# Fewer transposed products in the scan, and ScalarE's first activations of the next image in another order

**Profiler page.** How to read it: one execution, slowest core, us unless ns; L and a number is a source line. 1 busy time by engine, 2 the same in 40 slices (tenths; PEclk the granted TensorE clock), 3 DMA queues, 4 the chain that set the end, 5 groups by cost and what they waited for, 6 DMA issues and landing times.

```text
span 26274.3 us, 387148 instructions
## 1 busy us (share of the span) xinstructions
PE 24252.3 (92%) x96864; PEld 13557.9 (52%) x96864; DVE 24337.4 (93%) x17193; ACT 22766.6 (87%) x52523; POOL 20551.8 (78%) x11796
## 2 busy tenths in 40 slices
PE   8999999999999999999989999999999999999998
PEld 4555555555555555555545555555555555555555
DVE  8999999999999999999989999999999999999999
ACT  8888988889888988889878898888998888988888
POOL 7777977788777977779767887777987777977778
PEclk9999999999999999999999999999999999999999
DMA  4444544445444544445444554444544444544444
GB/s 155 132 134 132 170 133 133 134 144 158 132 134 133 163 140 132 136 133 169 129 124 142 157 160 143 145 144 143 164 151 143 145 143 142 172 143 144 144 143 148
DMA packets 1419236, 3790.06 MB, mean 144 GB/s; under 512 B 205888, under 2 KB 206016, under 8 KB 1416384
## 3 DMA queue, kind: packets, MB, share of 16 engines
q1 hardware_dynamic: 1416768, 3762.72, 46.0%
HBM read 3686.39 MB, written 47.19 MB: 142 GB/s over the span
## 4 chain that ended last, share of the span: by engine, by line
PE 15%; issue 13%; DVE 12%; ACT 8%; POOL 2%; DMA 1%; DVEq 0%; ACTq 0%; SPq 0%; POOLq 0%
PE ps L813 6%; DVE arena L1486 5%; DVE ps L1481 5%; ACT arena L1233 3%; PE ps L781 2%; ACT arena L1167 2%; POOL arena L1630 1%; PE ps L691 1%; PE ps L801 1%; PE ps L653 1%; PE ps L818 1%; PE ps L819 1%; DMA arena<-c_rows 1%; PE ps L638 1%; PE ps L823 1%
## 5 line engine op out<-in xcount | busy, mean ns | idle before, releaser
L1630 POOL TENSOR_TENSOR arena<-arena 128x768 f32<-128x768 f32 x9216 | 16572.7, 1825 | 1456.8 <-DVE arena L1486 1157.4
L813 PE MATMUL ps<-arena,consts 128*128 128x384 f32 x36864 | 13643.2, 493 | 239.5 <-ACT arena L1267 189.1
L1486 DVE TENSOR_TENSOR_SCAN arena<-arena,carry,ps 128x768 f32<-128x768 f32 x6144 | 10910.5, 1805 | 428.6 <-PE ps L781 259.2
L1167 ACT ACTIVATE arena<-arena,An 128x768 f32<-128x768 f32 x9216 | 8448.1, 930 | 549.4 <-POOL arena L1630 538.1
L813 PEld LDWEIGHTS ps<-arena,consts 128*128 128x128 f32 x36864 | 6316.9, 191 | 3962.8 <-issue 458.6
L1486 DVE TENSOR_TENSOR_SCAN arena<-arena,ps 128x768 f32<-128x768 f32 x3072 | 5287.5, 1746 | 400.5 <-PE ps L781 293.6
L1481 DVE TENSOR_TENSOR ps<-ps,arena 128x768 f32<-128x768 f32 x5216 | 4921.2, 943 | 304.4 <-PE ps L801 299.7
L1233 ACT ACTIVATE arena<-arena 128x64 f32<-128x64 f32 (+1 forms) x14976 | 4266.3, 367 | 457.1 <-PE ps L781 436.0
L781 PE MATMUL ps<-consts,arena 128*128 128x128 f32 x24000 | 3384.7, 277 | 989.3 <-DVE arena L1486 769.0
L1233 ACT ACTIVATE arena<-arena,bT 128x64 f32<-128x64 f32 (+1 forms) x14592 | 4170.0, 368 | 96.8 <-PE ps L781 75.9
L781 PEld LDWEIGHTS ps<-consts,arena 128*128 128x128 f32 x24000 | 2752.8, 142 | 2815.3 <-issue 1591.9
(11 more groups left out here) (183 smaller groups left out, 19135.0 us busy)
## 6 DMA issues: line engine op xcount, KB each, us to landing
arena<-c_rows SPq DMA_DIRECT2D x6144, 384.0 KB, 3.8
arena<-c_rows SPq DMA_DIRECT2D x6144, 192.0 KB, 3.6
arena<-x SPq DMA_DIRECT2D x32, 864.0 KB, 7.2
arena<-arena SPq DMA_DIRECT2D x384, 72.0 KB, 2.7
arena<-mid SPq DMA_DIRECT2D x32, 864.0 KB, 6.7
c_rows<-arena SPq DMA_DIRECT2D x96, 192.0 KB, 3.2
mid<-arena SPq DMA_DIRECT2D x16, 864.0 KB, 3.9
out<-arena SPq DMA_DIRECT2D x16, 864.0 KB, 3.9
```

The source lines that it names most:

```text
L813: mm = pe.matmul(y_part[:, h, :], ident, hC[it % NH][:, h * SEG:(h + 1) * SEG], start=(n == 0), stop=(n == NS - 1))
L1167: act.activation(state_at[it % NW], delta[g % 2], ACT.Exp, scale=An[:, slot(s) * NS + n:slot(s) * NS + n + 1]).then_inc(sem["da_ready"], 1)
L1486: dve.tensor_tensor_scan(a[:, ::back], a[:, ::back], slots[it % 2][:, ::back], 0.0 if k == 0 else carry[:, n:n + 1], ALU.mult, ALU.add).th ...
L1630: pool.tensor_tensor(hC[it % NH], state_at[it % NW], Csb[b], ALU.mult).then_inc(sem["hc_ready"], 1)
```

**Old kernel.**

| | before |
|---|---|
| profiled execution's own time, us | 26276.13 |
| span of its profile, us | 26274.3 |
| VectorE (DVE) busy, us | 24337.4 (93%) |
| TensorE (PE) busy, us | 24252.3 (92%) |
| ScalarE (ACT) busy, us | 22766.6 (87%) |
| GpSimd (POOL) busy, us | 20551.8 (78%) |
| granted TensorE clock, share of full | 0.981 |

**Reference program.**

```python
xc = silu(depthwise_conv(xc, conv_w, conv_b, 1))
xs = cross_scan(xc)                    # by rows, by columns, and both reversed
dbl = einsum('bkdl,kcd->bkcl', xs, x_proj_w)
dts, Bm, Cm = split(dbl)
delta = softplus(einsum('bkrl,kdr->bkdl', dts, dt_proj_w) + dt_proj_b)
def step(h, inp):
    d_t, u_t, B_t, C_t = inp
    h = h * exp(d_t[..., None] * A) + (d_t * u_t)[..., None] * B_t[:, :, None, :]
    return (h, einsum('bkdn,bkn->bkd', h, C_t))
```

**Modification.** For j = 0 and j = 2 block 13 is no longer turned, so 7 blocks of 16 are turned where it was 8; for j = 1 there are still 5, at other places. The very first group of an image keeps its own list. The activation that makes `u[0]` moves from the start of the next image into the tail, behind the ninth tap. The first strip's `planes` moves between the third and the fourth of ScalarE's six bias operations (L1301), and the third strip's `planes` moves from the tail to the start of the next image, behind `u[2]`.

```diff
-TURNED = {0: (2, 4, 6, 9, 10, 13, 14, 15), 1: (4, 6, 10, 13, 14), 2: (2, 4, 6, 9, 10, 13, 14, 15)}
+TURNED = {0: (2, 4, 6, 9, 10, 14, 15), 1: (3, 4, 9, 13, 15), 2: (2, 4, 6, 9, 10, 14, 15)}
 TURNED_FIRST = (6, 10, 13, 14)
...
             def front(layer):
                 bias = wcol("conv_b")
-                act.wait_ge(sem["conv_tap"], v("conv_tap", 9))
-                act.activation(u[0], conv, ACT.Silu, bias=bias[:, 0:1]).then_inc(sem["u_ready"], 1)
                 act.activation(u[2].rearrange("p (c r) -> p c r", r=H), conv.rearrange("p (r c) -> p c r", c=W),
                                ACT.Silu, bias=bias[:, 0:1]).then_inc(sem["u_ready"], 1)
-                planes(0, 3)
+                for g in (2, 3):
+                    planes(0, g)
...
+            def u_of_rows(at):
+
+                act.wait_ge(sem["conv_tap"], v("conv_tap", 18 * at + 9))
+                act.activation(u[0], conv, ACT.Silu, bias=wcol("conv_b")[:, 0:1]).then_inc(sem["u_ready"], 1)
...
                 for n in range(6) if more else ():
                     act.wait_ge(sem["f_q16"], v("f_q16", n + 1))
                     act.activation(f16[n], f16[n], ACT.Relu, bias=b1q[:, n % 3:n % 3 + 1]).then_inc(sem["f_b16"], 1)
-                if more:
-                    planes(1, 0)
+                    if n == 2:
+                        planes(1, 0)
                 for h in range(2):
...
-                    if more:
-                        planes(1, h + 1)
+                    if more and h == 0:
+                        planes(1, 1)
+                        u_of_rows(1)
...
-                for g in range(3):
+                for g in range(2):
                     planes(0, g)
+                u_of_rows(0)
```

**Estimate beforehand.** VectorE nearly sets the pace in the scan: 3 us more an image there, less 0.7 to 1 us between images, was netted as about 1.5 us an image, 45 us in all: 26320 us, range 26130 to 26510 us.

**After the run.** About level: a run takes 0.42% less time than it did.

The changed kernel takes 26167.49 us (median of 6 runs, 26162.31 to 26171.1) where the kernel before takes 26276.06 us: 109 us less, a ratio of 0.9958 with a 95% interval of 0.9945 to 0.9971. One of the six runs of the kernel before took 58796.38 us, a slow run that the ratio leaves out. The changed kernel is faster; 26320 us and a range from 26130 us had been forecast, so the time lies in the range, but on the other side of the time before.

A forecast was written before the change was run, and what follows sets the result against it.

The forecast's parts named there:

- the stretch between the images: Between images, early planes remove TensorE's 0.72 us wait for ScalarE, giving back 0.7 to 1 us in 30 of 32 passes.
- the twelve products: In the scan, VectorE gets twelve more products an image, about 1.03 us each; with shrinking waits, 3 us more an image.
- faster case: Lighter ScalarE and TensorE remove nearly all waits, also in the last slot and j = 1: 4 us less an image, 26150 us.
- three slots at 1.7 us more: Slots of three scan groups with seven turned blocks take some 113.3 us instead of 111.6 us, 1.7 us more.
- last slot: The last of the four slots, where columns are also added, was to grow by less than 1.7 us.
- the floor of a group with eight turned blocks: VectorE's least time for a scan group: 8 x 2.77 + 8 x 1.74 = 36.1 us, from steps of 2.77 and 1.74 us.
- remaining waits: VectorE's waits for ScalarE and TensorE, 3.4 us in a slot of three groups, shrink to an estimated 2 us in each.
- The price of a product: Each product given back to VectorE in the scan costs 943 ns and some latency, about 1.03 us.
- If the waits stay as they are ... up to 26600 us: Slow case: VectorE's scan waits do not shrink, so twelve products cost 11 us an image, up to 26600 us.
- the wait that it named: Between images, TensorE's 0.72 us wait for ScalarE, which the early planes can take away.
- early `u[0]`: Between images, making u[0] early gains nothing more, as the strips end later than it is wanted.

**Why the prediction was wrong.**

**The main cause of the gain.** The forecast was 26320 us, slower than before; the kernel became 109 us faster, mainly because the five turned blocks of j = 1 stand at other places. With these places alone it took 26181.5 us beside 26273.4 us, 92 us less. In the trace of the whole change the groups of j = 1 are 2.0 us shorter in a pass (one image in one layer, 32 in all), 65 us; the stretch between the images is 1.5 us shorter, and all other groups together 0.1 us. A turned block takes a product of 1.0 us from VectorE, but in the two groups that gained, TensorE was behind with other work, and VectorE waited instead. In group 1 of each pass the old turned block 6 stood beside the pieces of C that TensorE makes for the next chunk, 2.15 us each, and VectorE waited 1.6 us in the two blocks behind it; with two of three matmuls of these pieces left out the waits were gone with the old places too. With block 3 turned in place of block 6 and nothing else changed, the group was 1.2 us shorter. In group 3 TensorE has extra sums of 2.6 us ahead of the transposes of block 13. VectorE waited 1.43 us for these transposes with block 10 turned, and waits 0.43 us with block 10 plain, as it does a product meanwhile; 0.2 us more is saved as 13 and 14 are no longer both turned. This part is read from the trace and wasn't run apart. Now each of the two groups is 1.1 to 1.2 us shorter. The parts alone (92 us from j = 1, 28 us from ScalarE's order between the images, 1 us lost with block 13) make 119 us, where the whole change gave 109 us; the difference is within the intervals of the runs.

**Two steps failed.** The first: the forecast summed the twelve products and the stretch between the images, and gave the new places of j = 1 no term of its own; they were worth 2.0 us less a pass. The second: it priced the twelve products that block 13 gives back to VectorE at 3 us more a pass; measured were 0.1 us less. With a net forecast of 1.5 us more a pass, either one put right would have turned the sign or all but cancelled the loss. Its faster case, 26150 us, comes near the measured 26167 us, but by another way: it let ScalarE and TensorE, with less to do, take away the waits, also those of j = 1. There they have as many turned blocks as before, and only the places changed, so the nearness is in part luck. Nor do the terms of the forecast add up as written: 3 us more and 0.7 to 1 us less in 30 of 32 passes make 2.0 to 2.3 us a pass, about 26345 us, and three slots at 1.7 us more give 5.1 us, so that the 3 us need a last slot that is some 2 us shorter (it became 1.2 us shorter).

**The twelve products.** The forecast took the floor of a group with eight turned blocks as 36.1 us, with seven as 37.1 us, and added some 2 us of remaining waits to each slot of three groups. With block 13 alone the kernel took 26274.8 us beside 26273.4 us. Two sizes were off. The floors came from steps of the very last pass, 2.77 us for a plain block; in the 30 passes inside the loops the step is 2.71 us, or 2.68 us behind a turned one. With GpSimd's and TensorE's work cut, groups 13 and 14 with eight turned blocks take 35.3 to 35.5 us, and with seven they now take 36.3 us. And in these two groups no wait is left at the end: the third turned block in a row had been paid for by a wait of 0.7 us there, on GpSimd's product and TensorE's transposes for the next group, so leaving it out cost 0.3 us and not 1.0. One slot of the last pass could not stand for the others: groups 7 and 8, which hardly waited at their ends, paid 0.8 to 1.0 us, groups 15 to 17, where VectorE waited longer, got 0.3 to 0.6 us shorter, and one group of layer 0, where ScalarE was behind, 1.9 us.

**The price of a product** (1.03 us) was nearly right: with block 6 made plain in place of block 13, where VectorE had nothing to wait for, the kernel took 355 us more, 0.9 us for each of the 384 products. "If the waits stay as they are ... up to 26600 us" describes that kernel, at 26628 us.

**Between the images** the forecast of 0.7 to 1 us in 30 passes was right for the wait that it named: 0.88 us less ahead of the third strip of the convolution, 26 us, and 28 us for the kernel with this part alone. The stretch as a whole became 1.5 us shorter; the rest stays open, as kernels that don't touch this stretch differ in it by up to 0.9 us too. That the early `u[0]` gains nothing itself was argued and not tried apart.

**What to carry to other kernels.**

When an operation can be moved between engines block by block, where it is moved can decide more than how many are moved: here the same number of operations on each engine made the kernel 355 us slower or left it as it was. Look for the blocks in which the bottleneck engine waits behind another engine's extra work, and give it its own work there; take work from it where its neighbours are on time. And read the length of a step from several passes, inside and outside the loops, before a sum of many small steps is built on it.

**What the runs showed of the hardware.**

VectorE's step of one plain block was 2.71 us in the passes inside a loop and 2.77 to 2.78 us in the last pass of each layer, which stands outside the loops, with the same operations, in both kernels. The difference is idle time between the product and its scan: 0.10 us in the last pass, 0.035 us in the loops (medians over the scans that follow a product). Nothing here shows why. GpSimd has 20 sums, differences or products of 128 x 768 elements a group at 1.8 us each; by an estimate from 1.78 us from start to start and 1.82 us for one, that is 35.7 to 36.5 us a group, as much as VectorE needs. With 78% of the span busy it set the end of groups 12 to 14: with two of its operations cut, the step from their last scan to the next one fell from 3.91 to 3.06 us and from 3.36 to 2.94 us (twice).
